# An attention query loop: weights split in three bf16 parts, additions on GpSimd, the query in PSUM

## The edit

- The query is copied by ScalarE to a PSUM bank, half by half, and VectorE's multiplication reads it there; the multiplications go over the first half's keys, then over the second's.
- The seven additions over the keys go from VectorE to GpSimd.
- The weights are split in three bf16 parts: ScalarE rounds (high, middle, low part), and GpSimd forms the two remainders between. The parts of two keys (2 x 16 rows) stand stacked in 96 rows, so that one bf16 product spreads their sum. There are four turn-backs a query, each of two keys, at steps 4 to 7 of TensorE's round, in place of one at step 5, and each is taken by ScalarE as bf16.
- The output projection goes through one PSUM bank, in two halves one after the other, at steps 3 and 5.
- `heads` is a window that slides over one matrix a half, `unheads` is a sixteenth of its old columns, and both loads are shorter.
- VectorE's normalisation of the weights comes at step 2 of its round, not 3.

```diff
+    GROUPS = 4
+    PARTS = 3
+    TWO = T // GROUPS
+    ROW = TWO * NH
 
...
+    split = sb("split", [P, 4, GROUPS, PARTS, ROW], BF16)
+    rest = sb("rest", [P, 4, P])
+    w_row = sb("w_row", [PARTS * ROW, GROUPS, S], BF16)
...
+    def head_rows(s, c):
+        return heads[:, c, P - NH - NH * s:2 * P - NH - NH * s]
+
+    def key_of(i):
+        c, s = divmod(i, T)
+        return s, c
...
+            def split_rest(t, n):
+                whole = s_tok[:].rearrange("p n (j r) -> p n j r", j=GROUPS) if n == 0 else left
+                pool.wait_ge(soft_scalar.sem, soft_scalar.at(t, ("hi", "mid")[n]))
+                G.tensor_tensor(left, whole, taken[:, :, n], ALU.subtract).then_inc(soft_pool.sem, 1)
+
+            def add_part(t, s):
+                pool.wait_ge(mix_vector.sem, mix_vector.at(t, f"m{s}"))
+                if s > 1:
+                    pool.wait_ge(mix_pool.sem, mix_pool.at(t, f"a{s - 1}"))
+                if s == T - 1 and later(t):
+                    pool.wait_ge(out_tensor.sem, out_tensor.at(t - 1, "out1"))
+                G.tensor_tensor(mix[:] if s == T - 1 else mix_sum[:], part[:, 0] if s == 1 else mix_sum[:], part[:, s % 3],
+                                ALU.add).then_inc(mix_pool.sem, 1)
+
+            def queries(softened, mixed):
+                for s in range(1, T):
+                    if mixed is not None:
+                        add_part(mixed, s)
+                    if softened is not None and s in (3, 4):
+                        split_rest(softened, s - 3)
+
...
-            def turn_back(t):
-                pe.wait_ge(soft_vector.sem, soft_vector.at(t, "w"))
+            def turn_back(t, j):
+                if j:
+                    pe.wait_ge(soft_scalar.sem, soft_scalar.at(t, f"w{j - 1}"))
+                else:
+                    pe.wait_ge(soft_scalar.sem, soft_scalar.at(t, "lo"))
                 for n in range(4):
-                    last = nc.tensor.transpose(ps[:, 1, n * P:(n + 1) * P], s_tok[:, n, :], ident[:])
+                    last = mm(ps[0:PARTS * ROW, 1, n * P:(n + 1) * P], split[:, n, j, :, :].rearrange("p q r -> p (q r)"), identb[:],
+                              True, True)
                 last.then_inc(soft_tensor.sem, 1)
 
             def weigh(t, s):
-                if s == 0:
-                    pe.wait_ge(soft_scalar.sem, soft_scalar.at(t, "w"))
+                if s % TWO == 0:
+                    pe.wait_ge(soft_scalar.sem, soft_scalar.at(t, f"w{s // TWO}"))
 
                 if s >= 2:
                     pe.wait_ge(mix_vector.sem, mix_vector.at(t, f"m{s - 2}"))
                 elif not isinstance(t, int) or t:
                     pe.wait_ge(mix_vector.sem, mix_vector.at(t - 1, f"m{s - 2 + T}"))
                 for c in range(HC):
-                    last = mm(ps[:, 2 + 2 * (s % 2) + c, :], unheads[:, s * HC + c, :], w_row[:], True, True)
+                    last = mm(ps[:, 2 + 2 * (s % 2) + c, :], unheads[:, s % TWO, c, :], w_row[:, s // TWO, :], True, True)
                 last.then_inc(mix_tensor.sem, 1)
 
-            def put_out(t):
-                pe.wait_ge(mix_vector.sem, mix_vector.at(t, f"a{T - 1}"))
-                if not isinstance(t, int) or t:
-
-                    pe.wait_ge(res_vector.sem, res_vector.at(t - 1, "res"))
-                for o in range(HC):
-                    for c in range(HC):
-                        last = mm(ps[:, 6 + o, :], o_w[:, c, o * P:(o + 1) * P], mix[:, c, :], c == 0, c == HC - 1)
+            def put_out(t, o):
+                if o:
+                    pe.wait_ge(res_vector.sem, res_vector.at(t, "res0"))
+                else:
+                    pe.wait_ge(mix_pool.sem, mix_pool.at(t, f"a{T - 1}"))
+                    if later(t):
+                        pe.wait_ge(res_vector.sem, res_vector.at(t - 1, "res1"))
+                for c in range(HC):
+                    last = mm(ps[:, 7, :], o_w[:, c, o * P:(o + 1) * P], mix[:, c, :], c == 0, c == HC - 1)
                 last.then_inc(out_tensor.sem, 1)
 
...
                     if softened is not None and s == 0:
                         turn(softened)
-                    if softened is not None and s == 5:
-                        turn_back(softened)
-                    if mixed is not None and (not isinstance(mixed, int) or mixed) and s == 3:
-                        put_out(mixed - 1)
+                    if softened is not None and s >= 4:
+                        turn_back(softened, s - 4)
+                    if mixed is not None and later(mixed) and s in (3, 5):
+                        put_out(mixed - 1, s // 5)
 
...
+            def load_query(t, c):
+                if c:
+                    act.wait_ge(score_vector.sem, score_vector.at(t, f"prod{T - 1}"))
+                elif later(t):
+                    act.wait_ge(score_vector.sem, score_vector.at(t - 1, f"prod{PAIRS - 1}"))
+                nc.scalar.activation(ps[:, 6, :], qkv[:, c, tok_cols(t)], ACT.Copy).then_inc(query_scalar.sem, 1)
+
+            def exponent(t):
                 act.wait_ge(soft_vector.sem, soft_vector.at(t, "sub"))
                 nc.scalar.activation(s_tok[:], s_tok[:], ACT.Exp).then_inc(soft_scalar.sem, 1)
-                act.wait_ge(soft_tensor.sem, soft_tensor.at(t, "back"))
-                if not isinstance(t, int) or t:
-
-                    act.wait_ge(mix_tensor.sem, mix_tensor.at(t - 1, f"w{T - 1}"))
-                nc.scalar.activation(w_row[:], ps[:, 1, :], ACT.Copy).then_inc(soft_scalar.sem, 1)
-
-            scale(0)
-            soften(0)
-            scale(1)
-            with act.Fori(2, T) as t:
-                soften(t - 1)
-                scale(t)
-            soften(T - 1)
+
+            def split_parts(t):
+                parts = split[:].rearrange("p n j q r -> p n q j r")
+                left = rest[:].rearrange("p n (j r) -> p n j r", j=GROUPS)
+                act.wait_ge(soft_vector.sem, soft_vector.at(t, "w"))
+                nc.scalar.activation(parts[:, :, 0], s_tok[:].rearrange("p n (j r) -> p n j r", j=GROUPS), ACT.Copy).then_inc(soft_scalar.sem, 1)
+                act.wait_ge(soft_pool.sem, soft_pool.at(t, "rest1"))
+                nc.scalar.activation(parts[:, :, 1], left, ACT.Copy).then_inc(soft_scalar.sem, 1)
+                act.wait_ge(soft_pool.sem, soft_pool.at(t, "rest2"))
+                nc.scalar.activation(parts[:, :, 2], left, ACT.Copy).then_inc(soft_scalar.sem, 1)
+
+            def take_weights(t, j):
+                act.wait_ge(soft_tensor.sem, soft_tensor.at(t, f"back{j}"))
+                if later(t):
+                    act.wait_ge(mix_tensor.sem, mix_tensor.at(t - 1, f"w{TWO * j + TWO - 1}"))
+                nc.scalar.activation(w_row[:, j, :], ps[0:PARTS * ROW, 1, :], ACT.Copy).then_inc(soft_scalar.sem, 1)
+
+            def queries(scored, softened, more):
+                if softened is not None:
+                    exponent(softened)
+                if scored is not None:
+                    load_query(scored, 1)
+                if softened is not None:
+                    split_parts(softened)
+                    take_weights(softened, 0)
+                    take_weights(softened, 1)
+                if more:
+                    load_query(scored + 1, 0)
+                if softened is not None:
+                    take_weights(softened, 2)
+                    take_weights(softened, 3)
+                if scored is not None:
+                    scale(scored)
+
...
                 for i in pairs:
-                    s, c = divmod(i, HC)
-
+                    s, c = key_of(i)
+                    if s == 0:
+                        dve.wait_ge(query_scalar.sem, query_scalar.at(t, f"q{c}"))
                     if i >= AHEAD:
                         dve.wait_ge(score_tensor.sem, score_tensor.at(t, f"s{i - AHEAD}"))
                     elif not isinstance(t, int) or t:
                         dve.wait_ge(score_tensor.sem, score_tensor.at(t - 1, f"s{i - AHEAD + PAIRS}"))
 
                     V.scalar_tensor_tensor(prod[:, i % AHEAD, :], qkv[:, HC + c, tok_cols(s)], p_at[:, c, s, bass.ds(t, 1)],
-                                           qkv[:, c, tok_cols(t)], ALU.add, ALU.mult).then_inc(score_vector.sem, 1)
+                                           ps[:, 6, :], ALU.add, ALU.mult).then_inc(score_vector.sem, 1)
 
...
             def mixing(t, s):
                 dve.wait_ge(mix_tensor.sem, mix_tensor.at(t, f"w{s}"))
-                if s == 1 and (not isinstance(t, int) or t):
-
-                    dve.wait_ge(mix_vector.sem, mix_vector.at(t - 1, f"a{T - 1}"))
+                if s >= 3:
+                    dve.wait_ge(mix_pool.sem, mix_pool.at(t, f"a{s - 2 if s == 3 else s - 3}"))
+                elif s < 2 and later(t):
+                    dve.wait_ge(mix_pool.sem, mix_pool.at(t - 1, f"a{T - 2 + s}"))
                 V.tensor_tensor(part[:, s % 3], qkv[:, 2 * HC:3 * HC, tok_cols(s)], ps[:, 2 + 2 * (s % 2):4 + 2 * (s % 2), :],
```

(107 more changed lines are left out.)

## What the kernel has to compute

```python
qkv = x @ in_proj_weight.T + in_proj_bias
q, k, v = jnp.split(qkv, 3, axis=-1)
...
ac = jnp.einsum('tbhd,sbhd->bhts', q + r_w_bias, k)
bd = jnp.einsum('tbhd,rhd->bhtr', q + r_r_bias, p)
bd = _rel_shift(bd)[..., :t]
attn = jax.nn.softmax((ac + bd) * scale, axis=-1)
ctx = jnp.einsum('bhts,sbhd->tbhd', attn, v).reshape(t, b, e)
return ctx @ out_proj_weight.T + out_proj_bias
```

## Baseline

| | |
|---|---|
| time, median of 3 runs (range) | 2435.51 us (2431.79 to 2442.91) |
| the profiled execution: own time, span | 2443.07 us, 2441.0 us |
| query loop, first product to last weights taken | 1768.7 to 2017.1 us |
| busy in 1900 to 1950 us: PE, PEld, DVE, ACT, POOL | 48.72, 21.90, 49.52, 2.55, 0.00 us |
| granted TensorE clock in 1800 to 2000 us, in 2000 to 2050 us | 1.00, 0.93 |
| fp32 passes that sum scores (x256), that spread weights (x256), that project (x64) | 120.7, 120.2, 30.7 us busy |
| VectorE's products with the values (x64), mean of one | 77.5 us, 1213 ns |
| VectorE's softmax, mean of each step: maximum, subtraction, sum, reciprocal, product | 682, 692, 1006, 553, 691 ns |
| ScalarE in the loop, mean of one: scaled scores, exponential, weights taken | 688, 630, 597 ns |

### Its profile

How to read it: one execution, slowest core, us unless ns; L and a number is a source line. 1 busy time by engine, 2 the same in 40 slices (tenths; PEclk the granted TensorE clock), 3 DMA queues, 4 the chain that set the end, 5 groups by cost and what they waited for, 6 DMA issues and landing times. The chain is left out here.

```text
span 2441.0 us, 17102 instructions
## 1 busy us (share of the span) xinstructions
PE 2136.4 (88%) x5158; PEld 920.4 (38%) x5158; DVE 1719.8 (70%) x2056; ACT 789.0 (32%) x1162; POOL 1239.6 (51%) x544
## 2 busy tenths in 40 slices
PE   8881889989999998898888769798999997989998
PEld 3320333433433333333333323343444442433443
DVE  3657879879979979969978899534389997641000
ACT  2543534444444443443443424113300001302111
POOL 0789869868868868877887988100000003200000
PEclk9895999999989989989979989899999998999999
DMA  6243333333233332332332333001000003494221
GB/s 218 93 132 100 95 118 98 92 114 99 95 107 91 100 114 89 101 117 90 98 92 91 106 96 96 5 0 44 0 0 0 0 0 147 142 340 176 86 86 60
DMA packets 104148, 227.48 MB, mean 93 GB/s; under 512 B 14258, under 2 KB 25322, under 8 KB 97156
## 3 DMA queue, kind: packets, MB, share of 16 engines
q1 hardware_dynamic: 99220, 200.30, 25.8%
q10 hardware_dynamic: 2304, 16.78, 1.7%
q0 software_dynamic: 2544, 9.44, 1.0%
HBM read 201.83 MB, written 24.64 MB: 93 GB/s over the span
## 5 line engine op out<-in xcount | busy, mean ns | idle before, releaser
L361 POOL TENSOR_TENSOR h<-h,c_row 128x1024 f32<-128x1024 f32 x256 | 607.2, 2372 | 208.0 <-DVE h L898 207.8
L355 POOL TENSOR_TENSOR h<-du,b_row 128x1024 f32<-128x1024 f32 x256 | 604.7, 2362 | 107.0 <-PE ps L553 106.2
L898 DVE TENSOR_TENSOR_SCAN h<-ps,h 128x512 f32<-128x512 f32 x512 | 608.7, 1209 | 69.9 <-ACT ps L387 34.9
L387 ACT ACTIVATE ps<-delta,a_neg 128x512 f32<-128x512 f32 x512 | 349.3, 690 | 532.9 <-DVE h L898 532.0
L553 PE MATMUL ps<-h,ident 128*128 128x512 f32 x512 | 273.1, 663 | 24.5 <-POOL h L361 23.1
L553 PE MATMUL ps<-mx,up_w 128*128 128x512 f32 x512 | 248.5, 608 | 48.6 <-DVE m_act L927 48.6
L1622 POOL MEMSET base_f<- 128x128 f32 x1 | 0.2, 205 | 516.1 <-POOLq L1159 516.1
L553 PE MATMUL ps<-m_act,down_w 128*128 128x512 f32 x512 | 242.5, 596 | 2.9 <-DVE m_act L934 2.9
L1641 POOL DMA_DIRECT2D out_dram<-x_in x8 | 5.7, 717 | 330.7 <-DVE x_in L1848 330.7
L553 PEld LDWEIGHTS ps<-mx,up_w 128*128 128x128 f32 x512 | 90.5, 189 | 198.1 <-DVE m_act L927 128.9
L553 PEld LDWEIGHTS ps<-h,ident 128*128 128x128 f32 x512 | 101.3, 208 | 165.9 <-issue 128.3
(11 more groups left out here) (202 smaller groups left out, 2823.6 us busy)
## 6 DMA issues: line engine op xcount, KB each, us to landing
b_row<-bc_dram SPq DMA_DIRECT2D x256, 256.0 KB, 3.1
c_row<-bc_dram SPq DMA_DIRECT2D x256, 256.0 KB, 3.1
tw<-in_tw_dram SPq DMA_DIRECT2D x16, 1024.0 KB, 12.5
own_w<-mixed ACTq DMA_DIRECT2D x16, 1024.0 KB, 8.0
tw<-own_w SPq DMA_DIRECT2D x16, 1024.0 KB, 7.2
x_in<-in_x_dram SPq DMA_DIRECT2D x14, 1024.0 KB, 5.2
out_dram<-x_in POOLq DMA_DIRECT2D x8, 512.0 KB, 7.6
part_w<-base_part POOLq DMA_DIRECT2D x6, 512.0 KB, 6.6
```

The lines of the kernel that those rows point to most:

```text
L355: nc.gpsimd.tensor_tensor(h[:, k % TILES], du[:, 2 * half:2 * half + 2, :], spread_over(b_row[:, k % 2, :], 2), ALU.mult)\
L361: nc.gpsimd.tensor_tensor(h[:, k % TILES], h[:, k % TILES], spread_over(c_row[:, k % 2, :], 2), ALU.mult)\
L387: A.activation(ps[:, 2 + i, :], delta[:, r % 2, c, :], ACT.Exp, scale=a_neg[:, c, n:n + 1]).then_inc(scan_scalar.sem, 1)
L898: V.tensor_tensor_scan(v, ps[:, 2 + i, :], v, 0.0, ALU.mult, ALU.add).then_inc(scan_vector.sem, 1)
```

## Timing with the edit

Run time went up by 0.61%.

The changed kernel takes 2452.89 us (median of 6 runs, 2446.53 to 2457.21) where the one before took 2437.66 in the same comparison (6 runs, 2431.79 to 2442.91): a ratio of 1.0061, 95% interval 1.0038 to 1.0083. It is slower by 15 us. The profiled executions, at 2457.21 and 2443.07 us, have spans of 2455.4 and 2441.0.

What follows compares the result with a forecast made beforehand. The order of waits, not throughput, was taken to hold steady rounds at about 33.3 us, even with before; 2435.5 plus 8 for the second and third rounds made 2443, less a little for shorter loads: 2441 us, range 2415 to 2460.

Steps and rivals of the forecast that it cites:

- Order forbids the round of 25 us: Steady query loop: throughput alone would give about 25 us a round, but waits through in-order queues hold it at about 33.3.
- The unit costs: Query loop: a GpSimd addition takes 2.372 us, a remainder 1.2, and VectorE keeps some 24.7 us of work a round.
- The spreading: TensorE, each query: sixteen overlapped bf16 products spread the weights in about 4 us, in place of fp32 passes of 15.0.
- TensorE's work: Steady round: with the cheaper spreading of the weights TensorE is left some 23 us of work.
- TensorE's rest of the round: Behind the first turn-back: weigh, score, turn and output work, about 7.6 us, then VectorE's last product, 1.2.
- steady rounds that come out even: Query loop: a steady round takes about 33.3 us after the change, against 33.34 before.
- Second and third round: Start of the query loop: the second has nothing to hide the splitting behind, about 6 us more; the third perhaps 2.
- The tail: After the steady rounds: no change in time, as GpSimd adds there at VectorE's old pace.
- The shorter loads: Loads that the change shortens: a little less time, from the sum of 2443 us to the forecast 2441.
- a difference within 0.5%: Whole kernel: time within 0.5% of the kernel before, chance 0.40.
- the slower case: Whole kernel: slower than before by over 0.5%, chance 0.30.

## Afterwards

### Why the prediction was right on the order, and wrong on what stood behind the wait

The main cause of the measured outcome is a wait and what it does to TensorE's clock. The change frees a quarter of each round (VectorE's work falls from 33.0 to 24.8 us), but TensorE, in order, waits 7.78 us in each round for the last bf16 part of the weights, ahead of the first product that turns them back, and VectorE waits behind it; behind that wait TensorE runs at half pace (3.62 us for score passes that take 1.88). The wait gives back the gain: with the middle and low parts of the weights and GpSimd's two remainders left out, the first turn-back came in time and the kernel took 2386.25 us, 0.978 of before. The clock makes the rest: with the same wait filled with throwaway products it took 2439.54 us, 0.998 of before, against 2452.89 as changed, 1.006. By the traces the query loop grew from 268.10 to 285.74 us, and with the wait filled it took 267.97.

- **Order forbids the round of 25 us that the engines' work alone would allow.** The prediction followed the weights through ScalarE and through GpSimd's queue, behind the third and the fourth addition, to the first turn-back, done at 23.7 us of VectorE's round. Right: it is done at 23.3, having started at 22.6 (1928.35 against 1905.73), and moving the remainders ahead of the third addition took the kernel to 2420.36 us, with a wait of 3.40 us in place of 7.78.
- **The unit costs.** GpSimd at 2.37 us an addition and 1.2 a remainder: measured 2.352 and 1.156. VectorE at 24.7 us of work a round: 24.76. Right. The spreading was put too low, at about 4 us a query: it took 5.4, and 4.9 with the wait filled. TensorE's work, put at 23 us a round, took 25.1, and 23.2 where its clock stayed at 1.00 with one part of the weights only.
- **TensorE's rest of the round, put at 7.6 us, and a round of 33.3: right in the sum, wrong in two terms.** A round took 33.7 us on average. At full clock it is 31.25 (the kernel with the wait filled), so the chain was put 2 us too long: the turn-back starts 0.7 us earlier than forecast and what stands behind it is 1.4 shorter. And the term that was left out, TensorE slowing down behind an idle stretch, is 2.5 us a round. The two errors nearly cancelled, which was luck; the forecast of steady rounds that come out even (measured 168.69 us for five against 167.34) was no proof of its parts.
- **Second and third round, 6 and 2 us more:** 7.7 and 2.7. In the second the splitting has nothing to hide behind, as forecast: with the middle and low parts left out the round took 17.89 us in place of 23.38, so 5.5 of the 7.7 are theirs. The third came out by luck: with the wait filled it took 28.71 us, against 28.54 before, so all but 0.2 of its 2.7 us are the clock's, which was not counted.
- **The tail, forecast even because GpSimd would add there at VectorE's old pace, is the step that failed:** it is 5.9 us longer. The pace was right: from the first product of the last query's weights with the values to the last sum it took 21.4 us, against 21.1 before. What was left out is the wait and the clock. The first turn-back of the tail waits 8.92 us, and that first product starts 28.1 us after the last scores are scaled, against 24.7: 3.4 us. The last projection takes 3.78 us for each of its halves, with an addition of VectorE between them, against 5.56 us for both together before (four passes take 1.88 at full clock): from the last sum to the last addition 2.2 us more. Of the 5.9 us the clock is at least 2.8, since with the wait filled, as far as it was, the tail was 3.0 longer. With the middle and low parts left out it was 2.0 shorter than before.
- **The shorter loads, put at 2 us less:** not seen. The first scores were scaled at 1785.60 us, against 1785.39 before; from kernel to kernel this start moved between 1783.86 and 1803.46, so 2 us could not be told there.
- **The outcome:** 2441 us was forecast, with a difference within 0.5% as the likeliest case; it is 15 us slower, 0.61%, which is the slower case, with an interval (0.38 to 0.83%) that reaches over the bound. The loop was forecast 8 us longer and is 17.6: of the 9.6 between, the tail is 5.9, the second round 1.7, the five steady rounds 1.4 and the third 0.7.

The trace shows the clock's two levels: granted 0.50 in the 4.8 us behind the wait, 0.85 on average over a round that has the wait, and 1.00 where TensorE worked almost without a pause. The Trainium skill, "TensorE: Matmul & The Clock Gate", section "What's actually happening", says that the engine's clock is gated to 1.2 GHz when it has been idle and let up to 2.4 GHz when busy; the passes of 3.62 and 1.88 us agree.

### What to carry to other kernels

When work is taken off a full engine, follow the longest chain of small steps through every in-order queue before counting the gain: here the gain of 8.6 us a round waited behind two additions that could wait, and putting two instructions ahead of them was worth 32 us. A wait of TensorE can cost more than its length: here the products behind 7.78 us of it ran at half pace, 2.5 us a round and 13 us of the kernel, so a term for that belongs in the sum when a change makes TensorE wait in each round, and in the tail as well. A steady round that comes out as forecast is no proof of its parts: two terms off by 2 to 2.5 us hid each other.

### What the runs showed of the hardware

- Throwaway work can pay: 32 products in each wait (7.07 us) kept the granted clock at 1.00 in the steady rounds and made the kernel 13 us faster (2452.89 to 2439.54 us). With the remainders moved ahead of the additions, the waits in the five steady rounds were 3.32 to 3.41 us long, and the four passes behind them took 1.88 us once, 2.86 and 2.92 once each and 3.62 twice; behind a wait of 0.90 us they took 1.88.
- VectorE with two tensors in SBUF and GpSimd block each other: with the query read from SBUF a pair of multiplications took 3.49 us beside an addition, 1.40 with GpSimd idle and 1.40 from PSUM, and the kernel took 2496.84 us. The Trainium skill, "SBUF — State Buffer", section "SBUF: two separate sides", says that the two share a pair of ports that one instruction holds until it ends; the extra 2.09 us of the pair, nearly the whole of an addition, agrees.
